# Score products in two steps of two row tiles, value product later, quotients' transposition ahead of it

## Chip, cores and metric

One core of a Trainium2 chip runs the whole program. The metric is the device time of one execution in microseconds; the time before is the median of three runs.

## What is computed

64 sequences of 128 tokens (width 128) attend over 120 context rows each with 16 heads of width 8, under a causal and a padding mask; then every token goes through a shared feed-forward network and the two best of eight experts.

```python
x = x + xattn(layernorm(x), ctx, ctx, mask, wq, bq, wk, bk, wv, bv, wo, bo)
    # scores = Qh @ Kh^T / sqrt(8), causal and padding masks, softmax, @ Vh, then @ wo.T + bo
x = x + ffn(layernorm(x), ...)
    # top 2 of 8 experts by sigmoid(x @ gate_w + bias), gelu MLPs of width 512,
    # plus a shared MLP, each token divided by its largest absolute value
```

## The kernel before

**Tiling.** A batch is one sequence; four batches make a group (16 groups). The 16 heads of a batch are four row tiles g = 0..3 of four heads each: TensorE multiplies strips of 32 rows, one strip for each g, so four row tiles can lie on its four strips at once. Scores are made twice. Stage "A" (L1259 to L1278) gives scores with the queries on the partitions, 16 small mask products and four score products, and "max" (L798 to L806, VectorE) takes the negated maximum of each row from them. "nm" (L854) splits these maxima of a whole group in two bf16 parts, "nmT" (L1279, TensorE) transposes them, "nmTs" (L860) writes them out by head. Stage "B" (L1285 to L1298) makes the scores with the keys on the partitions and adds the transposed maxima with a selector product; "exp" (L724 to L735, ScalarE) takes the exponentials out of it into `prob`, and GpSimd's "B" (L1130 to L1136) cuts the causal triangle with selects. "PV" (L1299) is the value product over all four row tiles, "us" (L708) copies it, "tz" (L1312) transposes it, "norm" (L866) divides by the sums, "tO" (L1319) transposes the quotients back, "oTs" (L714) copies, "wo" (L1323) is the output product and "x1" (L875) adds it to the tokens.

**Order.** `stage_order` (L124) gives every stage a due time, sorts them all, and each engine runs its own stages in that order, each behind the semaphores it waits for. A slot is 7 us in this plan; batch t has its A in slot t, its B in slot t + 4, its value product in slot t + 5, its division in t + 6 and its output product in t + 7. The fractions behind `at(...)` give the place inside a slot: A .10, projections and transpositions for other groups (xT, q, k, V, one of them a slot) .20, tz .33, wo .40, B .50, x2T or router .65, PV .80, tO .82. Batches 57 to 63 have B and what follows at times of their own (`LATE_BATCH`), behind the end of the last slot. Once a group come layer norm statistics (ln, ln2), xhat and xh2 (ScalarE, .12), xb, rs1, rs2 (GpSimd). Every second group closes a portion for the routing: "route" 0, 1, 2, "rank", "place" (L896 on, L951) run mostly on VectorE, "scatter" (L1142) writes tokens to their expert's rows with two indirect DMAs a batch from GpSimd. For the portions 0 to 4 these times are given in `stage_order` (L207 to L211) from s, that is 7(4z + 10) for the portion that ends with group z. "w_split" (L669, L1105) prepares the experts' weights in nine of the first thirty slots.

**Banks.** PSUM has eight banks of 512 columns. `bank_table` (L268) deals five of them to A and B first come, first served, in the order of the plan, the other three to all other stages (from the first expert product on all eight to all). `EMPTIES` says how many banks a stage takes and which stage frees them. A takes four and B takes four; max and exp are stages of half a batch (i = 2b, 2b + 1), and each gives two banks back. `emptied` (L1166) is the wait of TensorE for the reader of a bank.

## Time and profile before

| what | value |
|---|---|
| median of 3 runs | 873.46 us (872.38 to 874.81) |
| the profiled execution | 872.59 us |
| its span | 870.9 us |
| mean granted clock of TensorE | 0.977 |
| TensorE, ScalarE, VectorE, GpSimd busy | 805.1, 651.8, 650.1, 557.0 us |

In the profile PE is TensorE, PEld its weight loads, DVE is VectorE, ACT is ScalarE, POOL is GpSimd and SP is SyncE. A row of the timeline merges neighbouring instructions of one line; the brackets at its end are idle time of the engine just before it and what ended it. The attention with its groups fills some 20 to 450 us, the expert products the rest.

### The profile page before, as it was taken

Reading aid. Unit: us, or ns where it says so; the run is one execution under the profiler, and the core shown is the slowest. Engines: PE = TensorE matmul, PEld = TensorE weight load, DVE = VectorE, ACT = ScalarE, POOL = GpSimd, SP = SyncE. Lnnn points to the kernel's source line nnn. Section 1 sums busy time; section 2 is a strip of 40 time slices with the busy share of each in tenths; the row PEclk is TensorE's granted clock in tenths of the full one; section 3 lists DMA queues with packets and bytes.
Section 4 is the critical chain, followed back from the end, with each engine's and each line's share of the span. In section 5 each row is a group of like instructions: output and inputs, shape, how many; then the busy total and the mean of one; then the engine's idle time right before and its main releaser. Section 6 shows DMA issues by size and latency. Waiting matters only on the chain.

```text
span 870.9 us, 21771 instructions
## 1 busy us (share of the span) xinstructions
PE 805.1 (92%) x7005; PEld 548.2 (63%) x7005; DVE 650.1 (75%) x1767; ACT 651.8 (75%) x1185; POOL 557.0 (64%) x647
## 2 busy tenths in 40 slices
PE   3899999989999999999987989999999999999994
PEld 1355554655555555555545767788888888888673
DVE  6756668677777786876656786877777787877797
ACT  2377987876777788777589878888888888889530
POOL 7267565796778878787567772356656666667540
PEclk9999999998999999999899899999999999999997
DMA  3633443361222322221001145567767788881983
GB/s 101 189 122 109 141 149 117 94 205 54 79 72 60 88 66 72 73 73 54 30 15 50 59 162 210 206 238 255 258 233 263 248 269 293 292 281 44 259 233 103
DMA packets 101382, 128.84 MB, mean 148 GB/s; under 512 B 21143, under 2 KB 81367, under 8 KB 95255
## 3 DMA queue, kind: packets, MB, share of 16 engines
q1 hardware_dynamic: 92183, 108.04, 38.8%
q0 software_dynamic: 9088, 19.42, 6.3%
q8 instruction: 58, 0.95, 0.5%
q14 instruction: 53, 0.43, 0.2%
HBM read 78.79 MB, written 40.56 MB: 137 GB/s over the span
## 4 chain that ended last, share of the span: by engine, by line
PE 61%; DVE 10%; issue 10%; POOL 10%; ACT 7%; SPq 1%; DMA 1%; ACTq 0%; DVEq 0%; POOLq 0%
PE bank L1291 9%; PE bank L1276 6%; ACT prob L734 5%; POOL y_scratch L1157 5%; PE bank L1371 4%; PE bank L1372 4%; PE bank L1373 4%; PE bank L1382 4%; PE bank L1384 4%; PE bank L1383 4%; PE bank L1296 3%; PE bank L1308 3%; PE bank L1269 3%; POOL xs_scratch L1150 2%; PE bank L1251 2%
## 5 line engine op out<-in xcount | busy, mean ns | idle before, releaser
L734 ACT ACTIVATE prob<-bank,padb,sc 120x512 f32<-120x512 f32 x256 | 178.1, 776 | 78.5 <-PE bank L1296 78.5
L1157 POOL DMA_INDIRECT y_scratch<-yo,ti x156 | 156.2, 1001 | 119.8 <-DVE yo L1067 83.9
L1135 POOL TENSOR_SCALAR_AFFINE_SELECT prob<-prob 120x512 f32<-120x512 f32 x256 | 161.6, 634 | 84.1 <-ACT prob L734 78.5
L804 DVE TENSOR_REDUCE nm<-bank 128x4 f32<-128x480 f32 x256 | 150.3, 649 | 65.8 <-PE bank L1276 65.7
L1046 DVE TENSOR_TENSOR gl<-gf,gh 128x512 fp32r<-128x512 f32 x220 | 152.1, 694 | 50.5 <-ACT gh L780 50.4
L1150 POOL DMA_INDIRECT xs_scratch<-x2r,idx x128 | 127.7, 998 | 33.4 <-issue 33.0
L780 ACT ACTIVATE gh<-gf 128x512 fp32r<-128x512 f32 x220 | 138.5, 630 | 5.1
L1291 PE MATMUL bank<-qblk,kT 32*120 32x512 f32 x512 | 115.6, 646 | 0.1
L775 ACT ACTIVATE gf<-bank,wt 128x512 f32<-128x512 f32 x156 | 105.7, 678 | 0.2
L1276 PE MATMUL bank<-kblk,qT 32*128 32x480 f32 x512 | 71.8, 626 | 1.2 <-DMA kblk<-kT 1.2
L1308 PE MATMUL bank<-prob,vm 120*32 120x128 f32 x2048 | 70.5, 279 | 0.4 <-ACT vm L706 0.2
L1308 PEld LDWEIGHTS bank<-prob,vm 120*32 120x32 f32 x2048 | 53.0, 111 | 20.7 <-issue 17.9
L1371 PE MATMUL bank<-xh,wt 128*128 128x512 f32 x156 | 64.8, 416 | 0.7 <-issue 0.7
L775 ACT ACTIVATE gf<-bank,shb 128x512 f32<-128x512 f32 x64 | 43.6, 681 | 25.1 <-DVE gl L1046 14.9
L1384 PE MATMUL bank<-gl,wt 128*128 128x512 f32 x156 | 61.7, 395 | 0.0
L1373 PE MATMUL bank<-xh,wt 128*128 128x512 f32 x156 | 61.6, 395 | 0.0
L1382 PE MATMUL bank<-gh,wt 128*128 128x512 f32 x156 | 61.5, 394 | 0.0
L1383 PE MATMUL bank<-gh,wt 128*128 128x512 f32 x156 | 61.4, 393 | 0.0
L1372 PE MATMUL bank<-xl,wt 128*128 128x512 f32 x156 | 61.3, 393 | 0.0
L1291 PEld LDWEIGHTS bank<-qblk,kT 32*120 32x120 f32 x512 | 43.1, 178 | 27.2 <-DVE nm L804 13.8
L1296 PE MATMUL bank<-nmT,selb 32*120 32x512 bf16 x256 | 54.2, 382 | 0.0
L1269 PE MATMUL bank<-mrow,causb 32*128 32x120 bf16 x1024 | 39.1, 222 | 13.1 <-ACT prob L734 12.4
(194 smaller groups left out, 1660.7 us busy)
## 6 DMA issues: line engine op xcount, KB each, us to landing
wt<-w_scratch SPq DMA_DIRECT2D x39, 1032.0 KB, 5.2
xt<-xs_scratch SPq DMA_DIRECT2D x39, 280.0 KB, 5.0
w_scratch<-x2t SPq DMA_DIRECT2D x8, 1024.0 KB, 5.2
wt<-y_scratch SPq DMA_DIRECT2D x28, 256.0 KB, 4.7
xs_scratch<-padc SPq DMA_DIRECT2D x15, 280.0 KB, 3.8
x<-in_x SPq DMA_DIRECT2D x16, 256.0 KB, 3.1
qblk<-qT SPq DMA_DIRECT2D x64, 64.0 KB
x_scratch<-x SPq DMA_DIRECT2D x16, 256.0 KB, 2.4
```

What stands on the lines that cost most here:

```text
L734: e.activation(prob[u % NP][0:LK, :], banks[bi][0:LK, :], ACT.Exp, scale=sc[0:LK, 0:1], bias=padb[0:LK, t:t + 1]).then_inc(a_ex, 1)
L775: e.activation(gf_[k % 2][:, :], banks[bank_of["up", n, i][0][0]][:, :], ACT.Gelu, bias=bias).then_inc(a_ge, 1)
L780: e.activation(gh_[k % RG][:, :], gf_[k % 2][:, :], ACT.Copy).then_inc(a_hi, 1)
L804: e.tensor_reduce(nm[:, g, i // 2, :], bk[:, 0:480].rearrange("p (j k) -> p j k", j=4), AX.X, ALU.max, negate=True).then_inc(v_mx, 1)
L1046: e.tensor_tensor(gl_[k % RG][:, :], gf_[k % 2][:, :], f(gh_[k % RG][:, :]), ALU.subtract).then_inc(v_lo, 1)
L1135: e.affine_select(out=pv, in_=pv, compare_op=ALU.is_ge, fill=0.0, base=0, pattern=[[0, 4], [1, 128]], channel_multiplier=-1).then_inc(p_cu ...
L1150: e.indirect_dma_start(xs_dram, bass.IndirectOffsetOnAxis(ap=idx[:, c, i:i + 1], axis=0), rows[:, i, :], None).then_inc(d_sc[n % NRB], 16)
L1157: e.indirect_dma_start(y_dram, bass.IndirectOffsetOnAxis(ap=ti_[r % NWS][:, c:c + 1], axis=0), yo_[r % NYO][:, c, :], None).then_inc(d_y[r ...
L1276: e.matmul(banks[b][:, 0:480], qT_[n % 2][32 * g:32 * g + 32, 128 * i:128 * i + 128], kblk_[n % 2][32 * g:32 * g + 32, i, :, :].rearrange( ...
L1291: e.matmul(banks[b][0:LK, :], kT_[n % 3][32 * g:32 * g + 32, LK * i:LK * i + LK], qblk_[n % 2][32 * g:32 * g + 32, i, :, :].rearrange("p j ...
L1308: ins = e.matmul(bk[32 * g:32 * g + 32, 128 * half:128 * half + 128], vm[0:LK, i, g, HEAD_AT[j]:HEAD_AT[j] + 32], prob[(4 * t + g) % NP][0 ...
L1371: e.matmul(bk[:, :], w[:, 128 * i:128 * i + 128], xh, start=True, stop=False)
```

## The change

A and B become stages of two row tiles (i = 2b and 2b + 1), each of which takes two banks, and max and exp free exactly the two of their own half, so the special case in `bank_table` goes. Half 0 of A stands at .10 of slot t and half 1 at .51; half 0 of B at .50 of slot t + 4 and half 1 at .11 of slot t + 5. In the order of TensorE A's half 0 is so followed by half 1 of another batch's B, and B's half 0 by A's half 1. PV goes from .80 to .92, tO from .82 to .70, nm from .43 to .70, nmT from .84 of the same slot to .05 of the next, and the scatter of the portions without times of their own 2.8 us forward. The products themselves, their operands and their number stay.

```diff
--- before.py
+++ after.py
@@ -156,32 +156,35 @@
         at(o - .4, "qb", n)
         for b in range(GB):
             t = o + b
-            at(t + .10, "A", n, b)
-            at(t + .11, "max", n, 2 * b)
-            at(t + .19, "max", n, 2 * b + 1)
+
+            at(t + .10, "A", n, 2 * b)
+            at(t + .12, "max", n, 2 * b)
+            at(t + .51, "A", n, 2 * b + 1)
+            at(t + .53, "max", n, 2 * b + 1)
             if t in LATE_BATCH:
                 times = LATE_BATCH[t]
-                us(end + times[0], "B", n, b)
-                us(end + times[0] + .01, "exp", n, 2 * b)
-                us(end + times[0] + .02, "exp", n, 2 * b + 1)
+                for h in range(2):
+                    us(end + times[0] + .01 * h, "B", n, 2 * b + h)
+                    us(end + times[0] + .01 * h, "exp", n, 2 * b + h)
                 for time, stage in zip(times[1:], ("PV", "us", "tz", "norm", "tO", "oTs", "wo", "x1")):
                     us(end + time, stage, n, b)
                 continue
-            at(t + 4 + .50, "B", n, b)
-            at(t + 4 + .50, "exp", n, 2 * b)
-            at(t + 4 + .52, "exp", n, 2 * b + 1)
-            at(t + 5 + .80, "PV", n, b)
-            at(t + 5 + .84, "us", n, b)
+            at(t + 4 + .50, "B", n, 2 * b)
+            at(t + 4 + .52, "exp", n, 2 * b)
+            at(t + 5 + .11, "B", n, 2 * b + 1)
+            at(t + 5 + .13, "exp", n, 2 * b + 1)
+            at(t + 5 + .92, "PV", n, b)
+            at(t + 5 + .96, "us", n, b)
             at(t + 6 + .33, "tz", n, b)
             at(t + 6 + .41, "norm", n, b)
-            at(t + 6 + .82, "tO", n, b)
-            at(t + 6 + .86, "oTs", n, b)
+            at(t + 6 + .70, "tO", n, b)
+            at(t + 6 + .74, "oTs", n, b)
             at(t + 7 + .40, "wo", n, b)
             at(t + 7 + .42, "x1", n, b)
         if n < NG - 1:
-            at(o + 3 + .43, "nm", n)
-            at(o + 3 + .84, "nmT", n)
-            at(o + 3 + .88, "nmTs", n)
+            at(o + 3 + .70, "nm", n)
+            at(o + 4 + .05, "nmT", n)
+            at(o + 4 + .09, "nmTs", n)
         else:
             us(end + .1, "nm", n)
             us(end + .6, "nmT", n)
@@ -206,7 +209,7 @@
         at(3 * e + 5.6, "w_store", e)
     for p, (a, z) in enumerate(PORTIONS):
         s = 7.0 * (4 * z + 10) - end
-        times = LATE_PORTION.get(p, (s + .8, s + 4.8, s + 11.8, s + 32.6, s + 32.8, s + 25.8, s + 38.9, 7.0))
+        times = LATE_PORTION.get(p, (s + .8, s + 4.8, s + 11.8, s + 32.6, s + 32.8, s + 25.8, s + 36.1, 7.0))
         for (stage, i), time in zip((("er", 0), ("route", 0), ("route", 1), ("rank", 0), ("place", 0), ("route", 2)), times):
             us(end + time, stage, p, i)
         for b in range(4 * (z - a)):
@@ -260,8 +263,8 @@
 
 
 
-EMPTIES = {"xT": ("xTs", 1), "k": ("k", 1), "q": ("q", 1), "V": ("V", 1), "A": ("max", 4), "nmT": ("nmTs", 1),
-           "B": ("exp", 4), "PV": ("us", 1), "tz": ("norm", 1), "tO": ("oTs", 1), "wo": ("x1", 1), "x2T": ("x2Ts", 1), "router": ("router", 1),
+EMPTIES = {"xT": ("xTs", 1), "k": ("k", 1), "q": ("q", 1), "V": ("V", 1), "A": ("max", 2), "nmT": ("nmTs", 1),
+           "B": ("exp", 2), "PV": ("us", 1), "tz": ("norm", 1), "tO": ("oTs", 1), "wo": ("x1", 1), "x2T": ("x2Ts", 1), "router": ("router", 1),
            "rank": ("place", 1), "up": ("gelu", 1), "down": ("ye", 1), "t_xT": ("t_xs", 1), "yT": ("yo", 1), "sum": ("fin", 1), "bo": ("bo", 1), "vis": ("vis", 1)}
 
 
@@ -283,11 +286,9 @@
         if stage in EMPTIES and not (stage == "down" and i):
             table[stage, n, i] = [pool(stage).pop(0) for _ in range(EMPTIES[stage][1])]
         if stage in freed_by:
-            by_half = stage in ("max", "exp")
-            had = (freed_by[stage], n, i // 2 if by_half else i)
+            had = (freed_by[stage], n, i)
             for g, (b, _) in enumerate(table.get(had, [])):
-                if not by_half or g // 2 == i % 2:
-                    pool(had[0]).append((b, had + (g,)))
+                pool(had[0]).append((b, had + (g,)))
     return table
 
 
@@ -724,7 +725,7 @@
                 elif stage == "exp":
                     t = GB * n + i // 2
                     for g in (2 * (i % 2), 2 * (i % 2) + 1):
-                        bi = bank_of["B", n, i // 2][g][0]
+                        bi = bank_of["B", n, i][g % 2][0]
                         u = 4 * t + g
                         e.wait_ge(m_B, u + 1)
                         if u == 0:
@@ -798,7 +799,7 @@
                 if stage == "max":
                     t = GB * n + i // 2
                     for g in (2 * (i % 2), 2 * (i % 2) + 1):
-                        bk = banks[bank_of["A", n, i // 2][g][0]]
+                        bk = banks[bank_of["A", n, i][g % 2][0]]
                         e.wait_ge(m_A, 4 * t + g + 1)
                         e.wait_ge(v_nm, n)
                         e.tensor_reduce(nm[:, g, i // 2, :], bk[:, 0:480].rearrange("p (j k) -> p j k", j=4),
@@ -1128,8 +1129,7 @@
                     e.tensor_tensor(x_[n % NX][:, :, :], x_[n % NX][:, :, :], bob[:, :].unsqueeze(1).to_broadcast([128, GB, 128]),
                                     ALU.add).then_inc(p_xb, 1)
                 elif stage == "B":
-                    for g in range(4):
-                        u = 4 * t + g
+                    for u in (16 * n + 2 * i, 16 * n + 2 * i + 1):
                         pv = prob[u % NP][0:LK, :].rearrange("p (j q) -> p j q", j=4)
                         e.wait_ge(a_ex, u + 1)
                         e.affine_select(out=pv, in_=pv, compare_op=ALU.is_ge, fill=0.0, base=0, pattern=[[0, 4], [1, 128]],
@@ -1182,11 +1182,11 @@
                 elif stage == "V":
                     e.wait_ge(a_V, n + 1)
                 elif stage == "A":
-                    e.wait_ge(v_mx, 4 * t + g + 1)
+                    e.wait_ge(v_mx, 16 * n + 2 * i + g + 1)
                 elif stage == "nmT":
                     e.wait_ge(v_nT, n + 1)
                 elif stage == "B":
-                    e.wait_ge(a_ex, 4 * t + g + 1)
+                    e.wait_ge(a_ex, 16 * n + 2 * i + g + 1)
                 elif stage == "PV":
                     e.wait_ge(a_U, t + 1)
                 elif stage == "tz":
@@ -1258,23 +1258,24 @@
                     ins.then_inc(m_V, 1)
                 elif stage == "A":
 
-                    if t == 0:
+                    if n == 0 and i == 0:
                         e.wait_ge(v_msk, 3)
                     e.wait_ge(d_m[n % 2], 64 * (n // 2 + 1))
                     taken = bank_of[stage, n, i]
+                    bi, g0 = i // 2, 2 * (i % 2)
                     for c in range(4):
-                        for g, (b, had) in enumerate(taken):
+                        for g, (b, had) in enumerate(taken, g0):
                             if c == 0:
                                 emptied(had)
                             e.matmul(banks[b][:, 0:480].rearrange("p (j k) -> p j k", j=4)[:, :, KB * c:KB * c + KB],
                                      causb[32 * g:32 * g + 32, c, :],
-                                     mrow_[n % 2][32 * g:32 * g + 32, i, c, :].unsqueeze(1).to_broadcast([32, 4, KB]),
+                                     mrow_[n % 2][32 * g:32 * g + 32, bi, c, :].unsqueeze(1).to_broadcast([32, 4, KB]),
                                      start=(c == 0), stop=False, skip_group_check=True)
                     e.wait_ge(d_kb[n % 2], 64 * (n // 2 + 1))
                     e.wait_ge(a_Q, n + 1)
-                    for g, (b, _) in enumerate(taken):
-                        e.matmul(banks[b][:, 0:480], qT_[n % 2][32 * g:32 * g + 32, 128 * i:128 * i + 128],
-                                 kblk_[n % 2][32 * g:32 * g + 32, i, :, :].rearrange("p j k -> p (j k)"), start=False, stop=True,
+                    for g, (b, _) in enumerate(taken, g0):
+                        e.matmul(banks[b][:, 0:480], qT_[n % 2][32 * g:32 * g + 32, 128 * bi:128 * bi + 128],
+                                 kblk_[n % 2][32 * g:32 * g + 32, bi, :, :].rearrange("p j k -> p (j k)"), start=False, stop=True,
                                  skip_group_check=True).then_inc(m_A, 1)
                 elif stage == "nmT":
                     bk = take(stage, n, i)
@@ -1286,14 +1287,15 @@
                     e.wait_ge(d_qb[n % 2], 64 * (n // 2 + 1))
                     e.wait_ge(a_K, n + 1)
                     taken = bank_of[stage, n, i]
-                    for g, (b, had) in enumerate(taken):
+                    bi, g0 = i // 2, 2 * (i % 2)
+                    for g, (b, had) in enumerate(taken, g0):
                         emptied(had)
-                        e.matmul(banks[b][0:LK, :], kT_[n % 3][32 * g:32 * g + 32, LK * i:LK * i + LK],
-                                 qblk_[n % 2][32 * g:32 * g + 32, i, :, :].rearrange("p j q -> p (j q)"), start=True, stop=False,
+                        e.matmul(banks[b][0:LK, :], kT_[n % 3][32 * g:32 * g + 32, LK * bi:LK * bi + LK],
+                                 qblk_[n % 2][32 * g:32 * g + 32, bi, :, :].rearrange("p j q -> p (j q)"), start=True, stop=False,
                                  skip_group_check=True)
                     e.wait_ge(v_nT, n + 1)
-                    for g, (b, _) in enumerate(taken):
-                        e.matmul(banks[b][0:LK, :], selb[32 * g:32 * g + 32, i, :],
+                    for g, (b, _) in enumerate(taken, g0):
+                        e.matmul(banks[b][0:LK, :], selb[32 * g:32 * g + 32, bi, :],
                                  nmT_[n % 2][32 * g:32 * g + 32, :, :].rearrange("p j q -> p (j q)"), start=False, stop=True,
                                  skip_group_check=True).then_inc(m_B, 1)
                 elif stage == "PV":
```

## Rows read from the trace of the kernel before

**Rows 1.** Chain that ended last, merged: start us, us, what (283 to 340)

```profile
283.31 1.26 PE bank L1291 x8
...
310.30 1.26 PE bank L1291 x8
...
336.19 1.26 PE bank L1291 x8
```

**Rows 2.** Stretch between two of these, by engine: us busy (instructions), clock, DMA

```profile
283.31:336.19 52.88, 51.40 (x654) 29.85 (x654) 40.74 (x130) 41.92 (x85) 42.78 (x54) 1.00 0.25 72
```

**Rows 3.** TensorE's timeline 283 to 317: start us, us, instructions, idle before

```profile
288.15 1.07 PE L1247 MATMUL bank<-cx,wk 128*128 128x480 f32 x2
289.06 0.27 PE L1317 MATMUL bank<-con,u 128*128 128x128 f32 x1
...
289.60 1.14 PE L1291 MATMUL bank<-qblk,kT 32*120 32x512 f32 x7
290.56 0.39 PE L1296 MATMUL bank<-nmT,selb 32*120 32x512 bf16 x3
290.58 0.59 PE L1291 MATMUL bank<-qblk,kT 32*120 32x512 f32 x1
...
291.32 1.06 PE L1339 MATMUL bank<-gw,x2t 128*128 128x8 f32 x8
292.31 1.08 PE L1308 MATMUL bank<-prob,vm 120*32 120x128 f32 x32
293.32 0.33 PE L1322 MATMUL bank<-con,on 128*128 128x128 f32 x1
293.58 0.40 PE L1269 MATMUL bank<-mrow,causb 32*128 32x120 bf16 x16
...
294.77 1.14 PE L1256 MATMUL bank<-wv,cx 128*120 128x128 f32 x8
295.75 0.27 PE L1317 MATMUL bank<-con,u 128*128 128x128 f32 x1
...
296.28 1.13 PE L1291 MATMUL bank<-qblk,kT 32*120 32x512 f32 x7
```

**Rows 4.** Timeline of all engines, 283 to 297

```profile
290.06 0.17 PEld L1291 LDWEIGHTS bank<-qblk,kT 32*120 32x120 f32 x1 [0.16 <-DVE nm L804]
...
291.22 2.79 ACT L734 ACTIVATE prob<-bank,padb,sc 120x512 f32<-120x512 f32 x4 [1.30 <-PE bank L1296]
...
294.87 2.35 DVE L804 TENSOR_REDUCE nm<-bank 128x4 f32<-128x480 f32 x4 [2.27 <-PE bank L1276]
```

**Rows 5.** VectorE's timeline in a route group, 297.9 to 310.6

```profile
298.00 0.87 DVE L787 BATCH_NORM_STATS2 st<-x 128x6 f32<-128x128 f32 x4
...
299.41 0.66 DVE L923 TENSOR_SCALAR s<-er 128x64 f32<-128x64 f32 x1
...
302.38 2.34 DVE L804 TENSOR_REDUCE nm<-bank 128x4 f32<-128x480 f32 x4
...
305.83 0.21 DVE L910 TENSOR_REDUCE m<-s 128x8 f32<-128x64 f32 x1
...
307.63 0.63 DVE L935 TENSOR_TENSOR Mb<-oh 128x64 bf16<-128x64 f32 x1
```

**Rows 6.** GpSimd's timeline, 319 to 333.5

```profile
321.86 1.03 POOL L1150 DMA_INDIRECT xs_scratch<-x2r,idx  x1 [0.17 <-issue]
...
324.17 1.28 POOL L1128 TENSOR_TENSOR x<-x,bob 128x512 f32<-128x512 f32 x1
325.70 2.63 POOL L1135 TENSOR_SCALAR_AFFINE_SELECT prob<-prob 120x512 f32<-120x512 f32 x4 [0.25 <-ACT prob L734]
...
330.76 1.04 POOL L1141 TENSOR_TENSOR rstd<-ve,nhalf 128x4 f32<-128x4 f32 x1
```

**Rows 7.** Two stretches of 4 us before and in half clock

```profile
192.00:196.00 4.00, 2.22 (x40) 1.08 (x34) 2.92 (x7) 3.22 (x6) 3.97 (x6) 0.97 0.31 108
196.00:200.00 4.00, 3.50 (x27) 1.50 (x28) 3.17 (x10) 2.07 (x6) 2.26 (x3) 0.50 0.16 47
```

## Prediction

> **What bounds the kernel now.** I read the chain that ended last first: it gives the pace. Batch steps of one group lie 26.99 us (route group, below) and 25.89 us (calm group) apart [rows 1], so a slot, one batch, takes 6.6 us where the plan says 7. Then the busy times of that stretch: in 52.88 us TensorE is busy 51.40, GpSimd 42.78, ScalarE 41.92, VectorE 40.74 [rows 2]. TensorE looks full, but matmul rows include standing ones, so I followed one slot instruction by instruction. B (scores for the exponentials) starts at 289.60; its fourth row tile loads only at 290.06, when a bank is read by the third maximum; the first exponential starts 1.62 us after B, four take 2.79; ScalarE stood 1.30 ahead of them [rows 3, 4]. A (scores for the maxima) runs 293.58 to 294.77, its first maximum starts 1.30 after it, four take 2.35 [rows 3, 4]. Four tiles a step on five banks make a loop: A, three maxima, B's last tile, three exponentials, A: 1.30 + 1.83 + 1.2 + 2.1 = 6.4 us. That loop, not TensorE's own work, sets the slot.
>
> **The change, part by part.** Each step takes two banks. In a slot the order on TensorE becomes A half 0 with B half 1 of an older batch (first pair), filler, transposition, output product; B half 0 with A half 1 (second pair), filler, quotients' transposition, value product. The slots of a group, by batch: 0 to 3. Fillers are q, k, V, xT after the first pair, x2T and router after the second in slots 0 and 1.
>
> A pair. A alone takes 1.20 (293.58 to 294.77), B's last tile 1.26 (290.06 to 291.32) [rows 3, 4]. No row shows A beside B; bounds: 1.20 if they run wholly together, 2.46 in series. Rows 3 have three bf16 selector products starting at 290.56 and an fp32 score product of the fourth tile at 290.58: strips work at once on different products. A half 0 uses strips 0 and 1, B half 1 strips 2 and 3. I take 1.36 with B second (issued some 0.1 later, an estimate), 1.30 with A second.
>
> TensorE's group. Value product 1.01, quotients' transposition 0.26, transposition and output product 0.53, k 0.91, V 0.98, router 0.99 (starts of successive rows) [rows 3]. q is taken as 0.96 and xT and x2T as 0.5 and 0.6, estimates from k and from half of V. Slots 0 to 3 sum to 6.0, 6.4, 5.4 and 5.3 (with 0.3 for nmT): 23.1 against 25.9 now. GpSimd needs for a group 4 times (2.62 for selects + 2.48 for scatter) and 1.28 + 1.04 + 1.04 = 23.8 [rows 6]. So the bank loop goes (its new half: pair, then 1.25 of maxima or 1.45 of exponentials, 2.6 to 3.1 us), and what comes next is whoever is late inside a slot.
>
> Walk of a calm group, from the start of slot 1 (0). Slot 1 runs free to 6.36. Slot 2: xhat stands on ScalarE ahead of the first pair's exponentials, so these start at 8.45; second pair 9.23 to 10.5; second maxima end 2.53 after their A (1.30 + 1.23), at 11.86; value product 10.8 to 11.8. GpSimd there: first selects 9.3 to 10.6, scatter to 13.05, xb to 14.35, second selects to 15.65, rs2 to 16.7 [rows 6]. Slot 3: first pair from 11.8, held 0.4 by the second exponential, second pair to 16.0. Its value product needs the selects of the half made in the same slot, and GpSimd is free at 16.7: selects to 18.0, value product 18.05 to 19.06 in place of 16.3, nmT, slot 0 at 19.35. Slot 0 takes 6.0: 25.4, with rank's 0.34 on TensorE 25.7, against 25.89: **-0.2**. Before the first scatter (slot 23; the routing starts at 18) GpSimd isn't late; nmT waits for nm until 18.0, the group is 24.4, with 0.4 for w_split's copies ahead of the exponentials (an estimate, one in three slots) 24.8: **-1.1**.
>
> The route group, where the change loses. VectorE works in order. In slot 2 it does ln2 and then route 0: 1.41 + 2.97 us, 298.00 to 302.38 [rows 5]. Today the four maxima of a slot are over early and only 1.1 us of this is late. Now the second maxima stand at .53 and end at 11.86; ln2 and route 0 last to 16.3; slot 3's first maxima are ready at 13.1 and end at 16.95 and 17.5. B half 0 needs the first of these banks, A half 1 the second: second pair 17.6 to 18.8 instead of 14.7 to 16.0. Then the moved nm: it was at .43 of slot 3, ahead of route 1; now it is due at 7(4z+11)+4.9, and route 1 at 7(4z+10)+11.8, 0.1 earlier. So route 1's 2.43 us (305.83 to 308.26) [rows 5] come between the last maxima (20.1) and nm, which ends about 23.1; nmT on TensorE waits for it with everything behind it (A, B, and through them ScalarE and GpSimd). TensorE would be done at 20.06. Slot 0 starts at 23.4 instead of 19.35: 29.4 a group against 26.99: **+2.4**. Bounds of this: 0 if slack that I don't see takes it, 4.4 (2.0 + 2.4, both pieces bare).
>
> Half clock. In 192 to 196 TensorE was busy 2.22 of 4 us, and in 196 to 200 its granted clock is 0.50, 1.2 GHz [rows 7]. A route group would leave it idle 2.5 and 3.3 us within 8.7. A stretch at half clock costs here about 3 us (6.8 us at half). I take two of five route groups; bounds none and five, 0 to +15.
>
> Other edits. The scatter moved from .557 to .157 lies behind half 1's selects; counted above. qb on SyncE now waits for B half 1 at .11 instead of .50 of the slot before; load_m and load_x are queued behind it, each wanted slots later: nothing, and up to 1 us a group were that cover gone. Twice as many wait instructions on TensorE: within the 0.1. In slots 61 to 63 and 0 to 3 an A half has no B beside it: 1.20 more each; two of these on the path, +2.4 (0 to 8).
>
> **Sum.** Batches 0 to 56 keep the regular order: 13.75 groups, of which 3.5 before routing, 5 route groups (portions 0 to 4), 5.25 calm. 3.5 x -1.1 = -3.9; 5 x 2.4 = +12; 5.25 x -0.2 = -1.0; clock +6; ends +2.4: +15.5. Against the profiled execution (872.6, of which 870.9 are span; the median of the runs is 0.9 above it): 888.1, **889** on the median.
>
> **Rivals.** (1) Faster: the late places overlap with slack, all groups reach 24.8 and route groups 1.1 more: 13.75 x 1.1 = 15 less, **858**; at TensorE's 23.1 throughout, 13.75 x 3.3 = 45 less, 828. For it: all four engines have 10 to 12 us free in 52.88 [rows 2] once TensorE's standing is counted, and slot 2 and 3 are two of four. Against it: GpSimd's 23.8 and the fixed order of VectorE. The Trainium skill, TensorEngine Tiling (Array Packing), Performance Considerations, says that after row tiling reading PSUM may become the limit; the trace agrees for the kernel before (ScalarE waiting 1.30, then TensorE waiting for a bank), and by that rule shorter turns of the banks should give this rival's time. (2) No change: route groups lose half as much (+6), the clock holds, the ends cost nothing: -3.9 - 1.0 + 6.0 = +1.1, **874**. For it: several places of the walk are decided by 0.1 to 0.4 us, and 2.4 is a difference of two sums near 27. (3) The halves don't run together: a pair takes 2.46, 2.2 us more a slot, TensorE's group 32 instead of 23.1; over 13.75 groups, less 26.45 now, +75: **950**. It decides from the point where a pair exceeds 2.1. The same page's Overview gives a 32-row product up to four times by tiling; two tiles alone would keep half of that. Against this rival: 290.56 and 290.58 [rows 3].
>
> **How the numbers follow.** Forecast (route groups and clock make it slower, 877 to 905) 0.50; rival 1 0.34, a fifth of it below 858; rival 2 0.12; rival 3 0.04. A measurement can tell about 0.3% here. Slower 0.54, same 0.12, faster 0.34. Range 858 to 905: it leaves out rival 3, the far part of rival 1 and a tenth above. Since both signs hold much, the forecast's own range is 877 to 905.
>
> **What would show it.** Right: ahead of nmT an idle time of about 3 us with VectorE's nm as releaser, five times, with route 1 between the maxima and nm; value products in slot 3 released by selects on GpSimd; A and B rows starting within 0.2 us of each other; groups of 25.7 and 29.4; more stretches at 0.50. Wrong: pairs over 2 us (rival 3), or groups alike at under 25 (rival 1). The prediction falls first if the route groups aren't longer than the calm ones.

## Result and the profile after

The changed kernel takes **915.4 us** (median; 910.0 to 919.05) against 872.64 (871.46 to 874.81) beside it: ratio 1.0481, 95% interval 1.0455 to 1.0506. 889 was forecast and 905 was the upper end of the range: the sign was right, the size was not. The profiled execution took 909.04 us, 36.45 more than the one of before. Of the four executions of e12 (below) one took 1811.37 us, and it is left out of that run's time and ratio.

First the stretch that answers to [rows 2], from the value product of batch 34 to that of batch 42, 8 slots (us, busy us of PE, PEld, DVE, ACT and POOL with instructions, granted clock, share of the DMA engines, GB/s); ahead of it three long stretches of the changed kernel:

```profile
30.00:230.00 200.00, 181.22 (x2210) 107.23 (x2208) 141.12 (x403) 151.49 (x292) 129.54 (x165) 0.93 0.39 122
230.00:410.00 180.00, 161.79 (x1929) 97.00 (x1927) 131.38 (x379) 127.33 (x248) 122.28 (x158) 0.87 0.22 63
410.00:476.00 66.00, 59.20 (x654) 35.63 (x654) 40.11 (x111) 40.54 (x77) 40.15 (x54) 0.87 0.13 39
...
292.02:353.46 61.44, 55.37 (x653) 33.19 (x652) 44.83 (x130) 42.84 (x84) 42.13 (x55) 0.86 0.21 63
```

Eight slots take 61.44 us in place of 52.88. VectorE is busy 44.83 against 40.74 with the same 130 instructions, TensorE 55.37 against 51.40 with 653 for 654; the granted clock is 0.86 in place of 1.00. The clock of the three long stretches in the kernel before:

```profile
30.00:230.00 200.00, 184.77 (x2269) 104.54 (x2266) 142.33 (x409) 153.79 (x302) 132.42 (x168) 0.98 0.40 125
230.00:410.00 180.00, 174.88 (x2209) 101.52 (x2208) 133.99 (x424) 140.28 (x277) 143.17 (x183) 1.00 0.24 71
410.00:476.00 66.00, 57.23 (x647) 34.50 (x645) 41.92 (x134) 50.78 (x98) 42.13 (x57) 0.90 0.11 33
```

With the clock either full (2.4 GHz) or half (1.2 GHz), a mean of c over a stretch means a share 2(1 - c) of it at half: 28 + 47 + 17 = 92 us after, 8 + 0 + 13 = 21 before.

**Where the time is lost.** I took the start of each batch's value product (32 matmuls) in every trace and compared its distance to the one four batches on, group by group, with before. Batches 11 to 15, 19 to 23, 27 to 31 and so on to 47 hold the route stages of portions 0 to 4 (route groups), those between don't (calm); from batch 51 on come portion 5 and the late batches, whose times are listed by hand. What each kernel's group lasts beyond that of before, us; the kernels of the experiments, told below, stand under it. Batch 0 starts up to 5.4 us later than before in some of the traces; the table, from batch 11 on, leaves that out:

| batches | 11-15 | 15-19 | 19-23 | 23-27 | 27-31 | 31-35 | 35-39 | 39-43 | 43-47 | 47-51 | 51-55 | 55-60 |
|---|---|---|---|---|---|---|---|---|---|---|---|---|
| kind | route | calm | route | calm | route | calm | route | calm | route | calm | late | late |
| before, itself | 27.5 | 25.8 | 31.6 | 28.5 | 27.0 | 25.9 | 27.0 | 25.9 | 27.1 | 26.0 | 28.3 | 31.6 |
| the change | 2.3 | -0.6 | 3.1 | 1.6 | 6.0 | 2.5 | 6.0 | 2.5 | 5.9 | 2.4 | -0.5 | 5.8 |
| nm ahead of route 1 (e1) | 1.4 | -0.5 | 0.6 | 2.1 | 4.1 | 2.1 | 5.2 | 2.6 | 3.8 | 1.9 | -0.5 | 8.1 |
| xb earlier (e2) | 3.3 | -0.6 | 3.4 | -2.3 | 5.2 | -0.6 | 5.2 | -0.6 | 5.7 | -0.7 | 0.4 | 5.8 |
| both (e3) | 1.4 | -0.5 | 1.7 | -2.2 | 4.8 | -0.6 | 3.8 | -0.6 | 3.0 | -0.7 | -0.6 | 8.1 |
| both, routing later (e4) | -2.8 | 1.3 | 0.5 | 0.9 | -1.2 | -0.3 | -0.7 | 0.5 | -0.8 | 0.4 | 0.0 | 13.8 |
| before, nm alone moved (e12) | 2.0 | 0.1 | 0.1 | 0.0 | 2.3 | 0.2 | 1.2 | 0.1 | 2.1 | 0.1 | 1.8 | -2.0 |

The changed kernel's row adds up to 37.0; ahead of batch 11 it stands 0.8 ahead, behind batch 60 it keeps the distance: 36.2, the 36.4 of the spans (907.3 and 870.9).

**A route group.** TensorE's timeline of the changed kernel, 257 to 266 us (start, us, instructions, idle before and its releaser); [rows 3] show the same steps before:

```profile
258.33 1.20 PE L1293 MATMUL bank<-qblk,kT 32*120 32x512 f32 x1 [3.64 <-DVE nm L805]
...
261.62 1.94 PE L1310 MATMUL bank<-prob,vm 120*32 120x128 f32 x32
264.46 0.27 PE L1285 MATMUL bank<-identb,nm 128*128 128x128 bf16 x1 [0.90 <-DVE nm L860]
```

VectorE's timeline ahead of and between them, which answers to [rows 5]:

```profile
250.97 0.86 DVE L788 BATCH_NORM_STATS2 st<-x 128x6 f32<-128x128 f32 x4
...
252.28 1.77 DVE L794 TENSOR_SCALAR ve<-mv 128x4 f32<-128x4 f32 x1
253.96 0.18 DVE L924 TENSOR_SCALAR s<-er 128x64 f32<-128x64 f32 x1
...
255.36 1.59 DVE L915 TENSOR_TENSOR eq<-eq,con 128x64 f32<-128x64 f32 x1
...
257.63 1.22 DVE L805 TENSOR_REDUCE nm<-bank 128x4 f32<-128x480 f32 x2
...
262.43 0.21 DVE L911 TENSOR_REDUCE m<-s 128x8 f32<-128x64 f32 x1
...
263.71 0.23 DVE L936 TENSOR_TENSOR Mb<-oh 128x64 bf16<-128x64 f32 x1
263.85 0.20 DVE L858 CAST nm<-nm 128x64 bf16<-128x64 f32 x1
264.08 0.23 DVE L860 TENSOR_TENSOR nm<-nm 128x64 bf16<-128x64 f32 x1
```

ln2 (250.97) and route 0 (253.96 to 257.7) stand ahead of slot 3's first maxima (257.63), on whose banks B waits 3.64 us at 258.33 (within that standing, at 257.8, the granted clock falls to half, 1.2 GHz, for 10.2 us); route 1 (262.43 to 263.9) stands ahead of nm, and nmT waits for it. Both were predicted. Two rows were not: ve, four numbers a partition, takes 1.77 us, and an eq of route 0 1.59 us (0.22 in route 1, at 262.94). GpSimd's timeline there:

```profile
252.16 1.27 POOL L1129 TENSOR_TENSOR x<-x,bob 128x512 f32<-128x512 f32 x1
253.38 1.25 POOL L1135 TENSOR_SCALAR_AFFINE_SELECT prob<-prob 120x512 f32<-120x512 f32 x2
254.61 1.05 POOL L1141 TENSOR_TENSOR rstd<-ve,nhalf 128x4 f32<-128x4 f32 x1
255.65 1.22 POOL L1135 TENSOR_SCALAR_AFFINE_SELECT prob<-prob 120x512 f32<-120x512 f32 x2
```

xb began 0.12 us ahead of ve; ve ended only at 254.05, when the first of GpSimd's two selects behind xb was over too (253.38 and half of 1.25). The long ve (1.62 to 1.77 us) comes in six groups running from 252 us on, in slot 2 of each, beside xb; the kernel before has none over 0.61.

**A calm group** has the long ve as well, and place and the next maxima queue behind it. VectorE:

```profile
285.28 1.62 DVE L794 TENSOR_SCALAR ve<-mv 128x4 f32<-128x4 f32 x1
286.81 0.21 DVE L961 TENSOR_TENSOR rows_<-bank,run 128x64 f32<-128x64 f32 x1
286.94 0.15 DVE L963 TENSOR_TENSOR run<-bank,run 128x8 f32<-128x8 f32 x1
...
288.04 1.22 DVE L805 TENSOR_REDUCE nm<-bank 128x4 f32<-128x480 f32 x2
```

and TensorE, whose xT takes the bank that rank filled and place reads:

```profile
287.14 0.66 PE L1240 MATMUL bank<-con,xhat 128*128 128x128 f32 x4 [1.53 <-DVE run L963]
```

Behind xT stand the output product and the next pair.

**The pairs do run together.** TensorE in slots 0 and 1 of a group:

```profile
272.13 0.34 PE L1270 MATMUL bank<-mrow,causb 32*128 32x120 bf16 x6
272.27 0.69 PE L1293 MATMUL bank<-qblk,kT 32*120 32x512 f32 x2
...
272.37 0.62 PE L1277 MATMUL bank<-kblk,qT 32*128 32x480 f32 x2
...
273.53 1.07 PE L1247 MATMUL bank<-cx,wk 128*128 128x480 f32 x2
...
274.98 0.69 PE L1293 MATMUL bank<-qblk,kT 32*120 32x512 f32 x2
275.00 0.40 PE L1270 MATMUL bank<-mrow,causb 32*128 32x120 bf16 x8
...
276.25 0.95 PE L1341 MATMUL bank<-gw,x2t 128*128 128x8 f32 x7
```

A pair takes 1.40 us (272.13 to 273.53) and 1.27 (274.98 to 276.25), for 2.46 in series: that is a lone A of 1.20 and hardly more.

### The profile page after: what moved, and what is told of

Same layout as the page of the kernel before. It is cut to its first block, busy times and chain, and to the rows that moved or that the text cites. A ratio compares the mean times of both kernels' runs of the same rounds, so it can differ in the third digit from the quotient of the medians.

```text
span 907.3 us, 21962 instructions
## 1 busy us (share of the span) xinstructions
PE 816.4 (90%) x7005; PEld 564.0 (62%) x7005; DVE 664.8 (73%) x1767; ACT 657.3 (72%) x1185; POOL 553.6 (61%) x647
## 4 chain that ended last, share of the span: by engine, by line
PE 56%; DVE 16%; issue 12%; POOL 11%; ACT 4%; DMA 1%; SPq 1%; DVEq 0%; ACTq 0%; POOLq 0%
PE bank L1277 7%; PE bank L1293 6%; POOL y_scratch L1157 5%; POOL xs_scratch L1150 4%; PE bank L1310 4%; PE bank L1270 3%; PE bank L1373 3%; PE bank L1375 3%; PE bank L1386 3%; PE bank L1384 3%; PE bank L1374 3%; PE bank L1385 3%; DVE nm L805 3%; PE bank L1251 2%; PE bank L1298 2%
## 5 line engine op out<-in xcount | busy, mean ns | idle before, releaser
L735 ACT ACTIVATE prob<-bank,padb,sc 120x512 f32<-120x512 f32 x256 | 184.5, 774 | 96.7 <-PE bank L1298 96.5
L1135 POOL TENSOR_SCALAR_AFFINE_SELECT prob<-prob 120x512 f32<-120x512 f32 x256 | 159.5, 636 | 131.3 <-ACT prob L735 128.4
L805 DVE TENSOR_REDUCE nm<-bank 128x4 f32<-128x480 f32 x256 | 155.9, 651 | 101.5 <-PE bank L1277 100.3
L1293 PE MATMUL bank<-qblk,kT 32*120 32x512 f32 x512 | 166.2, 690 | 19.5 <-DVE nm L805 19.5
L1277 PE MATMUL bank<-kblk,qT 32*128 32x480 f32 x512 | 147.7, 664 | 0.0
L1310 PE MATMUL bank<-prob,vm 120*32 120x128 f32 x2048 | 77.7, 298 | 2.7 <-POOL prob L1135 2.6
L1293 PEld LDWEIGHTS bank<-qblk,kT 32*120 32x120 f32 x512 | 44.1, 190 | 37.5 <-DVE nm L805 27.1
L1310 PEld LDWEIGHTS bank<-prob,vm 120*32 120x32 f32 x2048 | 58.0, 119 | 14.1 <-issue 8.7
L1298 PE MATMUL bank<-nmT,selb 32*120 32x512 bf16 x256 | 59.3, 403 | 0.0
L1270 PE MATMUL bank<-mrow,causb 32*128 32x120 bf16 x1024 | 56.3, 230 | 1.8 <-DVE nm L805 0.9
```

The costliest lines, as they stand in the source:

```text
L735: e.activation(prob[u % NP][0:LK, :], banks[bi][0:LK, :], ACT.Exp, scale=sc[0:LK, 0:1], bias=padb[0:LK, t:t + 1]).then_inc(a_ex, 1)
L805: e.tensor_reduce(nm[:, g, i // 2, :], bk[:, 0:480].rearrange("p (j k) -> p j k", j=4), AX.X, ALU.max, negate=True).then_inc(v_mx, 1)
L1135: e.affine_select(out=pv, in_=pv, compare_op=ALU.is_ge, fill=0.0, base=0, pattern=[[0, 4], [1, 128]], channel_multiplier=-1).then_inc(p_cu ...
L1277: e.matmul(banks[b][:, 0:480], qT_[n % 2][32 * g:32 * g + 32, 128 * bi:128 * bi + 128], kblk_[n % 2][32 * g:32 * g + 32, bi, :, :].rearran ...
L1293: e.matmul(banks[b][0:LK, :], kT_[n % 3][32 * g:32 * g + 32, LK * bi:LK * bi + LK], qblk_[n % 2][32 * g:32 * g + 32, bi, :, :].rearrange(" ...
L1310: ins = e.matmul(bk[32 * g:32 * g + 32, 128 * half:128 * half + 128], vm[0:LK, i, g, HEAD_AT[j]:HEAD_AT[j] + 32], prob[(4 * t + g) % NP][0 ...
```

## Experiments

Theory 1 is that VectorE's and GpSimd's order loses what the halves gain; its rivals are the halves themselves and the order of value product and transposition. Ratios are to the kernel before, run beside each; e1, e2, e4 and e5 shared a median of 875.35, e6 to e9 874.37, e3, e10 and e12 874.59, and e13 had 875.43.

**e1: nm ahead of route 1.**

```diff
-            at(o + 3 + .70, "nm", n)
+            at(o + 3 + .60, "nm", n)
```

> The changed kernel with nm due at .60 of its slot instead of .70, so that on VectorE it stands ahead of route 1 (.686) again; nothing else. Theory 1 (VectorE's order is what costs: ln2, route 0 and place ahead of slot 3's first maxima, route 1 ahead of nm, some of it stretched by GpSimd): in the five route groups nmT no longer waits for route 1's 1.4 to 2.4 us: 7 to 12 us less, 903 to 908. Theory 2 (the halves themselves cost: GpSimd's selects come too late for the value product, and the pairs take longer on TensorE): nmT is released a little earlier and the wait moves to the value product: 913 to 916.

906.8 us, ratio 1.0348 (1.0309 to 1.0387). That is within theory 1's 903 to 908. The table's row shows where: the five route groups lose 0.8 to 2.5 us less each, the last three 4.1, 5.2 and 3.8 in place of 6.0, 6.0 and 5.9; the calm ones stay. The profiled execution itself took 909.57, no less than the changed kernel's: it starts batch 0 4.2 us later and loses 8.1 in place of 5.8 in the late batches.

**e2: xb earlier**, so that VectorE's ve doesn't meet it.

```diff
-        at(o - 6 + .45 if n else -1.6, "xb", n)
+        at(o - 6 + .14 if n else -1.6, "xb", n)
```

> The changed kernel with GpSimd's xb due at .14 of slot 2 instead of .45, ahead of the scatter instead of behind it, so that it no longer runs while VectorE does ve of ln2; nothing else. Theory 1: ve takes 0.17 us again instead of 1.62 to 1.77, slot 3's first maxima come 1.5 us earlier in nine groups, and half clock falls less often: 10 to 18 us less, 897 to 905. Theory 2 (GpSimd's lateness itself is the limit): its work in the slot has the same sum, so 913 to 917, with ve short or not.

905.01 us, ratio 1.0336 (1.029 to 1.0383), the upper end of theory 1's 897 to 905. VectorE of this kernel, in the group of the long ve above:

```profile
254.79 0.38 DVE L791 BATCH_NORM_AGGREGATE mv<-st 128x2 f32<-128x6 f32 x4
255.20 0.17 DVE L794 TENSOR_SCALAR ve<-mv 128x4 f32<-128x4 f32 x1
```

and GpSimd, whose xb is now 1.3 us past when ve runs:

```profile
252.63 1.28 POOL L1129 TENSOR_TENSOR x<-x,bob 128x512 f32<-128x512 f32 x1
254.06 0.98 POOL L1150 DMA_INDIRECT xs_scratch<-x2r,idx  x1 [0.16 <-issue]
```

No ve of this trace is over 0.45 us. The calm groups lose nothing any more: +2.5, +2.5 and +2.4 have become -0.6, -0.6 and -0.7, 3.1 us each for 1.5 us of one instruction. With it went the wait of xT and the 6.8 us at half clock that each of these groups had in the changed kernel (from 288.6, 350.0 and 411.4 us); how the other 1.6 us divide between the two isn't shown.

In the late route groups the long eq is gone too (0.22 to 0.55 us), but the groups keep 5.2 to 5.7. TensorE's waits of 230 to 432 us (us, times, longest) in the changed kernel:

```profile
PE bank L1293 <- DVE nm L805: 10.9, 3, 3.6
PE bank L1240 <- DVE run L963: 4.6, 3, 1.5
```

and in e2, where the second one is gone:

```profile
PE bank L1293 <- DVE nm L805: 6.8, 3, 2.3
```

So in each of the three B still stands 2.3 us for slot 3's first maxima.

**e3: both.** The diffs of e1 and e2 together.

> The changed kernel with both small repairs, nm ahead of route 1 (.60) and xb earlier (.14); alone they gave back 8.6 and 10.4 us. Theory 1 (two separate costs, nm's wait behind route 1 and VectorE blocked beside xb): they add, 915.4 - 19 = 896, 893 to 899. Theory 2 (one and the same lateness of VectorE, so the second repair finds it gone): 902 to 907.

893.65 us, ratio 1.0203 (1.0153 to 1.0254). In ratios e1 gives back 1.33% and e2 1.45%, together 2.78%; e3 gives back 2.78%. The sums of the table's rows say the same: 6.1 and 12.7 us, together 18.8, against 19.6. They are two separate costs. The late route groups still lose 3.0 to 4.8, with B standing 2.3 us for slot 3's first maxima as in e2, behind ln2 and route 0.

**e4: both, and the routing three slots later** (route 1 four), so that route 0 falls in slot 1 and route 1 in slot 3 behind nm.

```diff
-        times = LATE_PORTION.get(p, (s + .8, s + 4.8, s + 11.8, s + 32.6, s + 32.8, s + 25.8, s + 36.1, 7.0))
+        times = LATE_PORTION.get(p, (s + 21.8, s + 25.2, s + 40.0, s + 53.2, s + 53.3, s + 46.3, s + 57.1, 7.0))
```

> The changed kernel with three moves: nm at .60, xb at .14, and the routing of portions 0 to 4 moved to slots in which VectorE has room (route 0 to slot 1 of the next group, route 1 behind nm in slot 3, route 2 to slot 0, rank and place to slot 1, scatter 21 us later); the halves of A and B, the value product and the quotients' transposition stay. Theory 1: all that holds slot 3's maxima but ln2 is gone, groups of some 25 us: 860 to 878. Theory 2: the halves are at fault and stay: 900 or more.

885.67 us, ratio 1.013 (1.0083 to 1.0177), above the 860 to 878 of theory 1, under the 900 of its rival. The table parts it: the late route groups are now 0.7 to 1.2 shorter than before, and up to batch 56 the kernel is 1.2 to 3.6 ahead of before from batch 31 on. But batches 55 to 60 lose 13.8. As all stages of the routing moved together, the run doesn't say which of them counts. The granted clock of 230 to 410 is back:

```profile
230.00:410.00 180.00, 168.00 (x2250) 104.90 (x2244) 144.99 (x440) 145.22 (x283) 142.51 (x185) 1.00 0.23 69
410.00:476.00 66.00, 58.36 (x585) 34.50 (x585) 32.59 (x105) 37.90 (x69) 36.24 (x50) 0.77 0.08 24
```

So the half clock of the middle went with TensorE's standing and isn't due to the pairs, which are all still there. Of that 0.77 the tail's loss can be cause or effect.

**e12: the move of nm alone (with nmT and its copy), in the kernel before.**

```diff
-            at(o + 3 + .43, "nm", n)
-            at(o + 3 + .84, "nmT", n)
-            at(o + 3 + .88, "nmTs", n)
+            at(o + 3 + .70, "nm", n)
+            at(o + 4 + .05, "nmT", n)
+            at(o + 4 + .09, "nmTs", n)
```

> The kernel before with only the move of nm (.70), nmT and its copy (0.21 slot later), behind route 1; steps of four row tiles as before. Theory 1 (nm behind route 1 costs because the halves' second maxima are late as well; alone it finds VectorE early): 873 to 878. Theory 2 (nm behind route 1's 2.4 us is a cost by itself, 1 to 2.4 us in each of five route groups): 880 to 887.

882.37 us (three executions, 881.81 to 886.94), ratio 1.0102 (1.0056 to 1.0147): theory 2. The waits of 230 to 432 in this kernel (us, times, longest) have it:

```profile
PE bank L1284 <- DVE nm L859: 8.6, 7, 2.9
```

It is 1.1 us in all in the kernel before. nm behind route 1 costs 1.2 to 2.3 us in most of the route groups (0.1 in one) and nothing in the calm ones; beside the halves e1 gave back 0.8 to 2.5.

**e5: the order of value product and transposition alone, in the kernel before.**

```diff
-            at(t + 5 + .80, "PV", n, b)
+            at(t + 5 + .92, "PV", n, b)
-            at(t + 6 + .82, "tO", n, b)
+            at(t + 6 + .70, "tO", n, b)
```

(and the copies behind them by as much.)

> The kernel before with one part of the change alone: the value product 0.12 slot further back (.92), the quotients' transposition ahead of it (.70), and their copies with them; A and B stay steps of four row tiles. Theory 1: no part in the loss: 870 to 877. Theory 2: the same. Theory 3 (the later value product is what costs, as it stands directly ahead of A and makes the copy us late): 885 or more.

880.68 us, ratio 1.0057 (1.004 to 1.0074): between the forecasts, over the 877 of theories 1 and 2 and under the 885 of theory 3. There is a cost, but its waits show that this is no pure test of the order:

```profile
PE bank L1284 <- DVE nm L859: 6.1, 7, 1.3
```

nmT stayed at .84 and came ahead of the value product; without that cover it stood 6.1 us for nm in seven groups. Those 6.1 us, against 1.1 before, are about the whole cost: that of an uncovered nmT. The changed kernel moved nmT behind.

**e6: as e4, portion 4 at the changed kernel's times** (`if p < 4` ahead of the later times), to part the tail from the rest.

> The halves with nm ahead of route 1 and xb earlier, and the routing of portions 0 to 3 moved three slots on (portion 4 keeps the changed kernel's times). The run with all five portions moved was 1 to 4 us ahead of the kernel before up to batch 56 and lost 11 us behind it, where the last portion's scatter met the late batches. Theory 1 (the order on VectorE was the loss, the rest is that late scatter): up to batch 47 as there, about 2 us ahead of before; behind it the changed kernel's tail, +6: 870 to 880. Theory 2 (the halves themselves cost the tail, wherever the scatter is): 884 to 890.

891.73 us, ratio 1.019 (1.0142 to 1.0237): 6 us over e4's median, with intervals that overlap. Portion 4's route group (43 to 47) loses 3.0 again, 51 to 55 another 3.2, and the tail still 9.6 (13.8 in e4). That is nearest theory 2's 884 to 890: the late batches lose wherever that portion's scatter is, and portion 4's own group loses on top, which neither theory had.

**e7: e6 with rs2 behind the second half's selects of slot 3.**

```diff
-        at(o + 10 + .80, "rs2", n)
-        at(o + 11 + .43, "nb2", n)
+        at(o + 11 + .13, "rs2", n)
+        at(o + 11 + .75, "nb2", n)
```

> As the run with portions 0 to 3 moved, and GpSimd's rs2 behind the second half's selects of slot 3, VectorE's nb2 behind it. In slot 3 the value product waited 1.55 us for selects with rs2 (1.04 us) ahead of them. Theory 1 (GpSimd's lateness is what a slot 3 still waits for): 1.0 to 1.5 us less a group in some 11 groups, 858 to 866. Theory 2 (that place has slack, or xhat 2 behind nb2 is late instead): within 3 us of the run without, 870 to 880.

882.13 us, ratio 1.0078 (1.0052 to 1.0104): 9.6 less than e6, nearer theory 1's 11 to 16 than theory 2's 3, though both theories had started from a lower e6. The wait that theory 1 names did shrink by the length of rs2: the value products of batches 10, 22, 26 and 30, each in slot 3, wait 1.86, 4.54, 1.91 and 1.50 us for selects in e6 and 0.86, 3.48, 0.87 and 0.52 here; those of the later groups wait 0.75 at most in e6, 0.51 here. Up to batch 50 that is 4.7 us, half of the 9.6; the rest isn't placed. At batch 42 it is 6.1 ahead of before. What it loses later has the first causes again, with portion 4 at the changed kernel's times (2.9 in batches 43 to 47) and with portion 5, whose times are listed by hand. TensorE's timeline of this kernel:

```profile
413.50 0.27 PE L1287 MATMUL bank<-identb,nm 128*128 128x128 bf16 x1 [2.88 <-DVE nm L862]
```

and VectorE's, where route 0 stands ahead of the maxima and nm:

```profile
408.62 0.53 DVE L926 TENSOR_SCALAR s<-er 128x64 f32<-128x64 f32 x1
...
411.12 0.22 DVE L932 SCALAR_TENSOR_TENSOR s<-oh,s 128x64 f32<-128x64 f32 x1
411.27 1.21 DVE L807 TENSOR_REDUCE nm<-bank 128x4 f32<-128x480 f32 x2
412.51 0.21 DVE L860 CAST nm<-nm 128x64 bf16<-128x64 f32 x1
```

**e8 and e9: e6 and e7 with value product and transposition in their old order** (.80 and .82).

> As the run with portions 0 to 3 moved, with the value product (.80) and the quotients' transposition (.82) back in their old order. Alone in the kernel before, the moved order cost 5 us. Theory 1 (it costs as much beside the halves): 4 to 6 us less than the run with the moved order. Theory 2 (the halves need the later value product, since its selects come later): 3 to 10 us more than it.

> Portions 0 to 3 moved, rs2 later and the old order of value product and quotients' transposition, all three. If both gains hold and add: 852 to 862, faster than the kernel before. If the value product at .80 stands waiting for the selects: 866 to 885.

894.06 us, ratio 1.0239 (1.0188 to 1.029), and 885.34, ratio 1.0138 (1.0074 to 1.0203): 2.3 and 3.2 us more than e6 and e7, with intervals that overlap. Beside the halves the new order shows no cost; if anything the later selects want the later value product. The one part of the change that no run takes alone is the scatter's 2.8 us.

**e10: all of it**: e4 with e7's rs2 and nb2, portion 5's route 0 behind nm (-30.30 for -31.36), and both halves of A at once in slots 62 and 63.

> The changed kernel with nm .60, xb .14, rs2 and nb2 behind GpSimd's and VectorE's work of slot 3, the routing of portions 0 to 4 three slots on, portion 5's route 0 just behind nm in place of just ahead of it (in the run with rs2 moved TensorE waited 2.88 us for nm there), and in slots 62 and 63, where an A half has no B half beside it, both halves of A at once. Theory 1 (order on VectorE and GpSimd is the whole loss, the tail's too): 5 us ahead of before up to batch 54 and not more than 3 us lost behind it, 862 to 872. Theory 2 (the late batches lose by the halves and the clock, whatever VectorE does): 876 to 888.

874.05 us, ratio 0.999 (0.9965 to 1.0015): level with before, between the two forecasts. It is 3 to 7 us ahead from batch 27 to batch 56 (-5.4 at 54) and 1.1 behind at batch 60: the late batches lose 6.5.

**e13: e10 with the halves of B of batches 57 to 59 in the regular order**, each beside an A half, and A apart to the end.

```diff
+                apart = {57: (-17.5, -13.23), 58: (-10.5, -6.23), 59: (-3.5, -2.26)}
...
```

> The run that mended nm, xb, rs2 and the routing (portion 5's route 0 behind nm too), with the A halves apart to the end, and the halves of B of batches 57 to 59 no longer issued together at one time but where the regular order would have them, each beside an A half (-17.5 and -13.23, -10.5 and -6.23, -3.5 and -2.26 us from the end of the slots). There, in the run before, four tiles of B and two of A met on five banks and TensorE waited 1.51 us for a maximum. Theory 1 (the tail's 6 us are the late batches falling out of their pairs): 3 to 6 us less than the 874.05 of that run, 868 to 871, faster than the kernel before. Theory 2 (the tail is late for the clock, at half speed some 15 us there, and by the last route): 872 to 877.

876.16 us, ratio 1.0014 (0.9989 to 1.0039): the same again, theory 2's number. Batch 57 comes 9.2 us ahead of before, yet batch 60 is 1.1 behind, as in e10. Something later than B's place holds batches 58 to 60; TensorE waits there 2.22 us for x2r on ScalarE and 2.03 for the quotients on VectorE, at 430 and 437 us, and from 432 to 450 us its granted clock is 0.50 throughout: batches 57 to 60 take 27.4 us in place of 17.1. Which of the waits and the clock holds it was not settled.

## Why the prediction was right or wrong

The terms, forecast against the changed kernel's row in the table (which holds the half clock's share, +6 in the forecast):

| step | forecast | measured |
|---|---|---|
| early groups | -3.9 | -0.8 |
| five route groups | 5 x 2.4 = +12 | 2.3 + 3.1 + 6.0 + 6.0 + 5.9 = +23.3 |
| calm groups, 51 to 55 with them | -1.0 | -0.6 + 1.6 + 2.5 + 2.5 + 2.4 - 0.5 = +7.9 |
| half clock | +6 | in the rows above and below |
| ends | +2.4 | +5.8 |
| sum | +15.5 | +36.2 |

Of the 20.7 us between the sums the route groups hold 11.3 and the calm groups 8.9. The medians lie 42.8 apart; the profiled execution of the changed kernel was 6.4 below its median.

- **Right**: the pairs (1.36 taken, 1.27 and 1.40 measured), so rival 3 fell. Right too the two pieces of the route group on VectorE: B waiting for slot 3's first maxima, and nm behind route 1. Their sizes differ from the walk: B stands 3.6 us where it had 2.9, and nmT 0.9 to 1.4 us for nm in the five route groups, not about 3. The second alone costs 1.2 to 2.3 us (e12); the upper bound of 4.4 for both was passed.
- **Failed first: the walk of the calm group, "25.7, against 25.89: -0.2".** It walked GpSimd and VectorE as engines that don't touch each other, and took ve at its short duration. The rows showed 1.62 to 1.77 us beside xb, and behind it a chain that the walk had left out: place on VectorE, rank's bank, xT. e2 takes exactly this away, and the calm groups then come to -0.6 or -0.7. That this is close to the -0.2 is luck in part: the walk had the value product of slot 3 wait some 1.7 us for selects there, and in e2's late calm groups it waits 0.1.
- **Mis-sized: the route group, "+2.4".** The first two measured 2.3 and 3.1; the last three 6.0, 6.0 and 5.9. These carry the long ve and a slow eq beside rs2 and selects, but that is the smaller part: without both (e2) 5.2, 5.2 and 5.7 are left. nm's place is 0.8 to 2.1 (e1). The 3.0 to 4.8 that e3 still has go when the routing is moved (e4), and with them the half clock, of which each of these groups has 10.2 us in the changed kernel and 6.8 to 13.7 in e2 and e3.
- The Trainium skill, SBUF — State Buffer, Who interferes with whom, says that VectorE and GpSimd share a pair of ports as an exclusive lock and that the loser blocks fully. The trace agrees that one blocks the other: 0.17 us became 1.77 beside xb, and was 0.17 again when xb was moved (e2); it was held longer than for the one instruction ahead of it (last section).
- **Failed: "I take two of five route groups" for the half clock.** 71 us more at half, in every group from 257 us on. By my 3 us for each 6.8 us at half these would be 31 of the 36 us; but no run separates them from the standing that brought them, and e4's 1.00 shows that they go with it. The executions of the changed kernel give a price of their own: 909.04 us at a mean clock of 0.941 and 919.05 at 0.926 are some 107 and 136 us at half, 0.35 us for each; by this estimate the 71 would be 25 of the 36, if the clock set the time and not the reverse. The bound "none and five" times 3 was too narrow, as it left out the calm groups.
- **Mis-sized: early groups.** Batches 0 to 6 went at 5.8 us a slot where before had 6.4, and gained 3.8 us, near the -3.9 forecast for all early groups; then 2.5 were lost from batch 6 to 7, and at batch 11 the gain was 0.8.
- **Mis-sized: ends.** +2.4 forecast, +5.8 measured, and 6.5 in e10. e5 and e12, without halves, lose nothing there, so it goes with the halves; its mechanism stays open.
- **Predicted and nearly absent**: the value product of slot 3 waiting for GpSimd's selects. In the changed kernel others are later, and it shows once, 1.86 us at batch 10; with these mended it shows in e4, 1.56, 0.75, 1.55 and 1.24 us at batches 30, 34, 38 and 46, of which 0.51, 0, 0 and 0.17 are left with rs2 moved (e10).
- **Rival 1** (faster, 858) would have needed 1.1 us a group throughout. With every order mended (e10) the 11 groups from batch 11 to 55 give 0.5 us each (+0.2 to -5.4), and the tail takes it back. The Trainium skill, TensorEngine Tiling (Array Packing), Performance Considerations, has PSUM reading as what may limit tiled products; the trace agrees for batches 0 to 6, where shorter turns of the banks gave 0.6 us a slot, and not behind them.

## What to carry to other kernels

When a step is cut in two, list for each engine in order what stands between the new halves: the second half inherits every queue that the first used to pass ahead of. Walk engines that share a resource together, and follow a late instruction on to the bank it frees. One that takes 0.17 us cost 3.1 us a group here, because a bank, a transposition and a clock stood behind it.

## What the hardware showed unexpectedly

VectorE's ve of 128x4 numbers, 0.17 us alone, took 1.62 to 1.77 us beside GpSimd's xb. By these rows it was held not only until xb ended (253.43) but through the select queued right behind it, to 254.05 us; in the calm group xb ends at 286.28, the first select at some 286.8, and ve at 286.90. GpSimd, with no gap between the two, kept VectorE out for both.
